# Gates transposed behind the rank product, self scores transposed before a batch's minima, and one copy of probabilities given to ScalarE

### What is the reference?

```python
# x [32, 32, 256], context [32, 257, 256], all float32
x = x + xattn(layernorm(x), context, mask)    # 16 heads, 257 keys per query, softmax
x = x + diff_attn(layernorm(x))               # 8 heads of two score maps each:
                                              # softmax(s0) - dw * softmax(s1); rms norm
x = x + moe(layernorm(x))                     # 8 experts, the top 2 per token:
  # gates = probs * top2_mask / sum;  y = sum_e gates_e * (silu(x Wg_e + bg) * (x Wu_e + bu)) Wd_e + gates @ bd
```

### Which lines change?

TensorE's `close_rank` gets a flag: in all tiles but the last, it also transposes the gates into another part of the same bank, and one signal covers both. VectorE's `attend_softmax` is split: the transpose and the maxima stand before the first minima of j = 3, and the subtraction (`attend_centre`) after its last. VectorE copies the turned gates right after the positions, ahead of the third minimum. At j = 0 of tiles with `close`, ScalarE makes the copy of the turned probabilities that VectorE made.

```diff
-            def close_rank(t):
+            def close_rank(t, turned=False):
...
-                mm(aside[:, 0:E], ones_sq[:, :], chosen_sum[:, :], start=False, stop=True
-                   ).then_inc(rank_ps, 1)
+                if turned:
+                    pe.wait_ge(gates_ready, t - 1)
+                ins = mm(aside[:, 0:E], ones_sq[:, :], chosen_sum[:, :], start=False, stop=True)
+                if turned:
+                    ins = nc.tensor.transpose(aside[0:E, P:2 * P], gates[:, :], ident[:, :])
+                ins.then_inc(rank_ps, 1)
...
                     if j == 3 and close:
-                        close_rank(t)
+                        close_rank(t, not is_last(t))
...
-                    if j == 3 and close and not is_last(t):
-                        turn_gates(t)
...
+            def turn1(b):
+                act.wait_ge(pT_ps, 2 * b)
+                a.copy(pT[1][:, :, :], bank[5][:, :].rearrange("p (k n) -> p k n", k=KT)).then_inc(pT1_evac, 1)
...
+                        if g == 1 and j == 0 and close:
+                            turn1(b)
...
             def close_gatesT(t, aside):
-                dve.wait_ge(gT_ps, t - 1)
+                if isinstance(t, int) and t >= T - 1:
+                    dve.wait_ge(gT_ps, t - (T - 2))
+                else:
+                    dve.wait_ge(rank_ps, t - 1)
...
                 step(w.tensor_reduce(s1_max[:, :], s1[:, :, :], AX.X, ALU.max))
+
+            def attend_centre():
+
                 w.tensor_tensor(s1[:, :, :], s1[:, :, :],
...
+                    if j == 3 and attend and not is_last(t):
+                        attend_softmax(t)
                     mask_scores(t, j, 0)
                     mask_scores(t, j, 1)
-                    if has_prev:
+                    if has_prev and not (j == 0 and close):
                         turn1(b)
...
                     if j == 3 and close:
                         close_rank(t, aside)
+                        if not is_last(t):
+                            close_gatesT(t, aside)
                     mask_scores(t, j, 2)
                     mask_scores(t, j, 3)
+                    if j == 3 and attend and not is_last(t):
+                        attend_centre()
                     if j == 3 and close:
                         close_slots(t)
-                        if not is_last(t):
-                            close_gatesT(t, aside)
...
-                    if j == 3 and attend and not is_last(t):
-                        attend_softmax(t)
```

More of the change, by code:

```diff
@@ L1329, in _ @@
             turn0(B)
-            act.wait_ge(pT_ps, 2 * B)
-            a.copy(pT[1][:, :, :], bank[5][:, :].rearrange("p (k n) -> p k n", k=KT)).then_inc(pT1_evac, 1)
+            turn1(B)
             attend_exp(T - 1)
```

### What did one profiled run look like?

The page is one execution under the profiler, slowest core; times in us unless marked ns, Lnnn a source line. Parts: engine busy times, 40 slices in busy tenths (PEclk is TensorE's granted clock), DMA queues, the critical chain, the costliest instruction groups (busy, mean ns, idle before and its releaser), DMA issues. The chain is left out here.

```text
span 486.9 us, 11406 instructions
## 1 busy us (share of the span) xinstructions
PE 454.7 (93%) x3598; PEld 314.4 (65%) x3598; DVE 279.7 (57%) x1014; ACT 213.1 (44%) x592; POOL 189.0 (39%) x292
## 2 busy tenths in 40 slices
PE   8999999999999999999999999999888799999991
PEld 7777676686676676677677578565554366666661
DVE  4644444667667766855766767887865233333330
ACT  1266555554654555455355545633352233333330
POOL 5221043253344334444425415525543444444422
PEclk9899999999999999999899999999999899999997
DMA  8604604112700510611411112413344445555531
GB/s 266 213 23 129 222 25 151 46 35 50 156 32 22 161 54 22 162 32 43 155 28 32 34 45 93 136 44 121 26 138 92 115 130 132 132 138 131 131 75 22
DMA packets 37266, 46.16 MB, mean 95 GB/s; under 512 B 7928, under 2 KB 29440, under 8 KB 37232
## 3 DMA queue, kind: packets, MB, share of 16 engines
q1 hardware_dynamic: 31968, 39.55, 26.4%
q0 software_dynamic: 4928, 6.05, 8.1%
q10 hardware_dynamic: 336, 0.14, 0.1%
HBM read 39.78 MB, written 6.03 MB: 94 GB/s over the span
## 5 line engine op out<-in xcount | busy, mean ns | idle before, releaser
L1481 DVE CUSTOM_DVE_ANT_0 work<-bank,mask_add 128x257 f32<-128x257 f32 x128 | 49.6, 424 | 68.4 <-PE bank L823 68.0
L1311 ACT ACTIVATE work<-work,s_min 128x257 f32<-128x257 f32 x128 | 64.1, 502 | 35.8 <-DVE s_min L1481 35.6
L737 PE MATMUL bank<-arena,wk 128*128 128x256 f32 x256 | 65.7, 400 | 0.3 <-DMA arena<-in_ctxT 0.3
L751 PE MATMUL bank<-wv,arena 128*128 128x256 f32 x256 | 60.5, 379 | 0.0
L737 PEld LDWEIGHTS bank<-arena,wk 128*128 128x128 f32 x256 | 47.1, 194 | 10.9 <-issue 3.8
L751 PEld LDWEIGHTS bank<-wv,arena 128*128 128x128 f32 x256 | 48.9, 191 | 6.8
L588 POOL DMA_INDIRECT out<-work,ids x23 | 36.6, 1591 | 41.8 <-ACT work L1242 30.9
L567 POOL TENSOR_TENSOR spread<-same_query,p_inv 128x128 f32<-128x128 f32 x32 | 12.8, 400 | 87.3 <-DVE p_inv L1490 87.3
L922 PE MATMUL bank<-arena,work 128*128 x184 | 43.9, 382 | 1.9 <-ACT work L1234 1.9
L894 PE MATMUL bank<-arena,zeros 128*128 x92 | 44.5, 607 | 1.1 <-ACT zeros L1219 1.1
L1564 DVE TENSOR_TENSOR work<-bank,qT 128x512 f32<-128x512 f32 x23 | 15.9, 689 | 51.2 <-PE bank L894 51.2
(11 more groups left out here) (227 smaller groups left out, 802.8 us busy)
## 6 DMA issues: line engine op xcount, KB each, us to landing
qT<-expert_bias SPq DMA_DIRECT2D x23, 512.0 KB, 3.7
arena<-in_ctxT SPq DMA_DIRECT2D x32, 256.0 KB, 2.8
arena<-in_gate_w SPq DMA_DIRECT2D x8, 512.0 KB, 5.7
arena<-in_up_w SPq DMA_DIRECT2D x8, 512.0 KB, 7.1
arena<-in_down_w SPq DMA_DIRECT2D x8, 512.0 KB, 7.5
x_all<-in_x SPq DMA_DIRECT2D x4, 256.0 KB, 5.2
expert_x<-xn SPq DMA_DIRECT2D x8, 128.0 KB, 1.8
out<-y SPq DMA_DIRECT2D x8, 128.0 KB, 1.8
```

The source lines that it names most:

```text
L737: ins = mm(bank[0][:, oc * KM:(oc + 1) * KM], wk[:, c, oc * P:(oc + 1) * P], ctx_b[j][:, c, :], start=(c == 0), stop=(c == DC - 1))
L751: ins = mm(bank[1][:, kt * D:(kt + 1) * D], ctx_b[j][:, c, kt * P:(kt + 1) * P], wv[:, c, :], start=(c == 0), stop=(c == DC - 1))
L1311: a.activation(p_exp[i][:, g, :], s_m[g][:, :], ACT.Exp, bias=s_min[:, g:g + 1], scale=-1.0, accum_out=p_sum[i][:, g:g + 1]).then_inc(exp_ ...
L1481: w.tensor_tensor_reduce(out=s_m[g][:, :], in0=bank[2 + g % 2][:, 0:K], in1=mask_add[:, :], scale=1.0, scalar=BIG, op0=ALU.add, op1=ALU.mi ...
```

### How fast was the old version?

| what | value |
|---|---|
| time, median of three runs | 491.64 us (488.72 to 493.99) |
| the profiled execution, its time / its span | 488.7 us / 486.9 us |
| busy share of the span: TensorE, VectorE, ScalarE, GpSimd | 93%, 57%, 44%, 39% |
| TensorE from 200 to 247 us: busy of 47.00 us, mean granted clock | 44.99 us, 0.96 |
| eight key-projection matmuls, line 737, at 223.65 us / at 233.73 us | 1.99 us / 3.65 us |

### What was predicted before the run?

TensorE, busy 93% of the span, was taken to bound the kernel where the change acts. The terms summed as 1.6 + 3.2 + 1.7 - 1.0 = 5.5 us saved, for a forecast of 486 us, range 481 to 490.5.

### Faster or slower?

The edit saved 0.89% of the run time.

The changed kernel takes 485.84 us, the median of 20 executions (482.48 to 490.13). The kernel before takes 490.47 us beside it (487.62 to 494.35, also 20). The ratio is 0.9911, with a 95% interval of 0.989 to 0.9933: about 4.4 us, or 0.9%. The ratio leaves out executions more than 1.5% above the fastest of their kernel, so it is not quite the quotient of the two medians. The traced execution took 486.28 us, with a span of 484.5 us.

A forecast was written before the change was run, and what follows sets the result against it.

The forecast's parts named there:

- the larger chance: Chances for the whole kernel: 0.55 faster by over 1%, 0.41 within 1%, 0.04 slower by over 1%.
- the granted clock: Matmuls behind the seed in one tile: 3.65 us instead of 1.99; a shorter stop may save 1.7 us, half counted at most.
- The two stops at a tile's end: TensorE's waits: 1.6 us for the positions should go, and 3.2 of 3.9 us at the seed for the transposed gates.
- The charge for the early transposes and maxima: VectorE's first minimum starts about 0.2 us later in each of five tiles, 1.0 us charged against the gains.
- The weights of self-attention: Earlier centring, exponential, sums and GpSimd products take 1.7 us off TensorE's 2.6 us wait for the turned weights.
- The copy on ScalarE: In batch 0 VectorE loses a 0.69 us copy ahead of the weights' transposes; ScalarE's should end before the weighing needs it.
- The feared late copy: Strongest opposing case: copy late for the weighing, early transposes holding minima, about 1 us more in six tiles; about 493 us.

### Why the time came out as predicted though one term had the wrong sign

The forecast was 486 us, a sum of 5.5 us taken from 491.64 us. The measured time was 485.84 us. The kernel before settled at 490.47 us, so the gain is 4.4 us by the ratio, and the change ended just inside 1% rather than beyond it, which had been given the larger chance. That the times agree so closely is luck in part. The starting time was 1.2 us too high, which hides that the gain was 1.1 us smaller than the sum. And one term of the sum was off by 5.2 us, which the granted clock, counted in no term, made up in part.

**Main cause.** TensorE bounds the loop. In the kernel before, it stood still twice at the end of each tile, 0.32 us for the positions and 0.72 us for the turned gates. Turning the gates behind the rank product, and copying them before the third minimum, removed both. With this part alone the kernel took 481.42 us against 488.57 us; with everything but this part it took 490.69 us, no faster than before.

**The two stops at a tile's end: right.** Forecast: 1.6 and 3.2 us to go. In the trace the first wait is gone (1.6 us), and the second fell from 3.9 to 0.4 us.

**The charge for the early transposes and maxima: about right.** They were charged 1.0 us of later minima. VectorE's idle time there took up most of the 1.4 us of added work, as forecast. In the list of waits, the scores' wait for the minima grew only from 1.5 to 1.9 us. Against the kernel with the gates part alone, however, the stretch of TensorE from the gates' transpose to the seed is about 0.24 us longer in each of the five tiles (2.18 against 1.94 us), 1.2 us in all.

**The weights of self-attention: the step that failed.** The prediction let VectorE's sums and GpSimd's products follow the earlier exponential, and took 1.7 us off TensorE's 2.6 us wait for the turned weights. The wait rose to 6.1 us instead. The exponential did come earlier, 1.02 us behind the start of the seed instead of 3.26, and the factors with it, but the prediction left out what else stands in GpSimd's list. There, two indirect stores of the slots, 1.09 and 0.96 us long, stand ahead of the products. VectorE now makes the slots behind the centring, and completes them 1.50 us after the seed starts instead of 0.40 us before it. So the stores start late and the products queue behind them and three others: these begin 1.98 us after their factors, not 0.39. With the slots put ahead of the centring, and nothing else altered, the wait fell to 3.0 us and the kernel took 482.04 us against 488.57 us. Even then none of the forecast 1.7 us came: the wait was 2.6 us before, and VectorE still stood 0.77 us for GpSimd ahead of the transposes. The Trainium skill, "DMA: Bandwidth & Descriptors", section "SWDGE vs HWDGE vs iDMA", says that descriptors of DMAs issued from GpSimd are computed in software on its own cores. The trace fits this, though it does not show what is computed: both stores occupy GpSimd's list for about 1 us each.

**The copy on ScalarE: no effect.** It was to shorten the way to the weights' transposes. VectorE idles there for GpSimd, 1.37 us in the tile shown, so the 0.69 us were free. With the copy back on VectorE that idle time was 0.75 us, and the kernel took 483.93 us, beside 483.83 us of the unaltered change, each against 488.6 us before. The feared late copy did not show: TensorE's list of waits has none for it.

**What filled the hole: the clock.** By the list of waits the change saves 1.6 + 3.5 - 3.5 - 0.4 = 1.2 us, far less than 4.4. From the self-attention's values matmuls in the first tile of the loop that has them to those in its last, TensorE took 232.30 us before (88.60 to 320.90) and 228.95 us after (89.13 to 318.08), 3.35 us less. Of this, 1.66 us are one group of matmuls at a lower granted clock, 3.65 against 1.99 us. It stands right behind the two stops of one tile; the same group ran at full clock in the other four tiles. The windows of the kernel before around it (length, busy us of each engine, granted clock, DMA share, GB/s):

```profile
228.00:233.00 5.00, 4.06 (x69) 2.30 (x61) 3.51 (x24) 2.77 (x9) 0.68 (x2) 1.00 0.19 52
233.00:238.00 5.00, 4.90 (x14) 3.74 (x15) 3.75 (x10) 1.30 (x4) 2.62 (x4) 0.66 0.21 54
```

The granted clock falls from 1.00, the level of 2.4 GHz, to a mean of 0.66, so TensorE ran for part of that stretch at 1.2 GHz. The prediction named this, counted half of its 1.7 us at most, and kept it out of the sum. Over many executions the clock may be worth more. Its mean was 0.990 for the changed kernel in its first 20 executions; when it was run again, it was 0.9927, against 0.9844 for the kernel before beside it. That difference of 0.0083, times 487 us, gives an estimate of at most 4 us. Where the stop was lengthened to 1.26 us, three of five tiles fell. Where the stops were filled with matmuls that nothing reads, none fell and the mean clock rose to 0.991. And none fell in the five traces of kernels that have the gates part. So the stops cost twice, once as waits and, in some tiles, once more in the clock behind them. The Trainium skill, "TensorE: Matmul & The Clock Gate", section "Loop structure matters more than you think", says that matmuls behind long waits for DMAs run at the lower clock. These runs agree for the direction, and show it behind stops for VectorE of no more than 1.26 us.

**What stays open.** How the 4.4 us divide between waits and clock is not settled. The one pair of traces gives 1.7 us of waits and 1.66 us of clock, and the mean clocks allow up to 4 us. One execution of each kernel at the same mean clock of 0.991 took 485.72 and 484.35 us, which leaves 1.4 us to the waits, but that is a single pair. The mean clock also counts falls that the change does not touch: in six of the eight traces, the kernel before and the changed one among them, one group of matmuls behind the loop runs at the lower level too. Why one tile of five falls and its equals do not, the runs do not show. The filled stops made each tile longer than meant, so they bound the clock's share in the level, not in time.

### What carries over to other kernels?

Work moved earlier on one engine moves something else later: follow what was displaced, here the slots, through the next engine's list before counting the gain. A short stop of the bounding engine should be priced with the granted clock behind it, in several executions, since one trace shows only one draw. And try the parts of a change alone: here one part brought 7.1 us by the medians, and the whole 4.4 to 4.8. The intervals of these times overlap, but the traces say the same: the loop took 227.20 us with the one part and 228.95 us with the whole.

### What was not expected of the hardware?

- TensorE's granted clock fell behind stops of about a microsecond in a loop that is busy otherwise: once in five tiles with stops of 0.32 and 0.72 us, three times in five with one of 1.26 us. It did not fall behind waits of 1.00 and 1.32 us for the turned weights, elsewhere in the changed kernel's loop.
- One 128x128 by 128x256 float32 matmul leaves two records and takes about half a microsecond: three of them took 1.56 us.
